# Pacing GpSimd's indirect DMAs in a four-layer graph and expert network: marks of VectorE and ScalarE, and pairs of waited scratch writes

## The edit

The scatters of the sort become 150 and wait for `rows_made` instead of `moved`; layer one's gathers get a second wait per group, on a mark of ScalarE; 30 scatters are put ahead of the wait for the end of layer one, and 36 behind it instead of 40. A helper `rest` writes one partition of a scratch tile (`iotai`) twice, and waits for each write. It follows each fourth scatter of one call (the calls of the sort ask for one scatter each, so it never follows there), and each second pair of gathers in the third layer, so every fourth gather.

```diff
+        def rest(e):
+            for _ in range(2):
+                e.memset(iotai[0:1, :].bitcast(FP), 0.0).then_inc(Q.up(), 1)
+                e.wait_ge(*Q.now())
...
         def attr_scatters(e, n):
-            for c in range(recs_next[0], min(EC, recs_next[0] + n)):
+            first = recs_next[0]
+            for c in range(first, min(EC, first + n)):
...
+                if (c - first) % 4 == 3:
+                    rest(e)
                 recs_next[0] = c + 1
...
-                for c in range(190):
-                    if c >= 16:
-                        e.wait_ge(*sort_s.moved.at(2 * (c - 16)))
+                for c in range(150):
+                    e.wait_ge(*sort_s.rows_made.at(min(EC - 1, 13 * c // 5)))
                     attr_scatters(e, 1)
...
                         if g >= GB and j % 2 == 0:
                             e.wait_ge(*half(weighed, 2 * (g - GB) + j // 2))
+                            c = MOVES * (g - FIRST) + 1
+                            if j == 2 and 0 <= c < EC:
+                                e.wait_ge(*sort_d.lanes_made.at(sort_d.act_cols.index(c)))
+                            elif j == 2 and g - 3 < SG:
+                                e.wait_ge(*oht_kept.at(g - 3))
...
+                attr_scatters(e, 30)
                 e.wait_ge(*begun.last)
-                attr_scatters(e, 40)
+                attr_scatters(e, 36)
...
                     gather_rows(e, slot(g), KVTAB, n, kv_in.sem(n))
+                    if n % 2:
+                        rest(e)
```

## The program it belongs to

```python
x = x + L0_gnn(layernorm(x), edge_index)      # layer one: weights exp(-leaky(...)) per edge, sums by src
x = x + L0_ffn(layernorm(x))                  # 32 experts, top 1
x = x + L1_gnn(layernorm(x), edge_attr_8, edge_attr_4, edge_index)   # needs the attributes of each edge
x = x + L1_ffn(layernorm(x))                  # 6 experts, top 2
x = x + L2_gnn(layernorm(x), src, dst)        # attention: softmax over edges of each dst, K and V of src
x = x + L2_ffn(layernorm(x))                  # 8 experts, all used
x = x + L3_gnn(layernorm(x), src, dst)        # attention again
x = x + L3_ffn(layernorm(x))                  # 8 experts, top 2
```

## The kernel as it stood

| | before |
|---|---|
| median of 3 runs | 4719.64 us |
| profiled execution, its time / span | 4729.31 / 4727.6 us |
| TensorE busy | 3693.2 us (78%) |
| VectorE busy | 3212.5 us (68%) |
| ScalarE busy | 2681.5 us (57%) |
| GpSimd busy | 2596.5 us (55%) |
| mean granted TensorE clock | 0.877 of full speed |

### One profiled run, no edit

The page is one execution under the profiler, slowest core; times in us unless marked ns, Lnnn a source line. Parts: engine busy times, 40 slices in busy tenths (PEclk is TensorE's granted clock), DMA queues, the critical chain, the costliest instruction groups (busy, mean ns, idle before and its releaser), DMA issues.

```text
span 4727.6 us, 74255 instructions
## 1 busy us (share of the span) xinstructions
PE 3693.2 (78%) x19152; PEld 2475.2 (52%) x19152; DVE 3212.5 (68%) x8314; ACT 2681.5 (57%) x8902; POOL 2596.5 (55%) x2641
## 2 busy tenths in 40 slices
PE   6879999542799999877667777689999956666665
PEld 2347777531444444667445555456655544445554
DVE  9986888443599999775788888633333446666653
ACT  6856998321588888634357777632333246656422
POOL 5777777477788888145176666330000057777244
PEclk9989999676799999888888988899999977777688
DMA  3024444542333334234376666500000033343434
GB/s 136 22 60 106 106 106 106 71 115 79 81 91 91 92 91 89 39 109 126 106 193 177 178 178 178 139 1 1 14 14 18 0 100 101 100 101 101 52 120 146
DMA packets 278819, 441.36 MB, mean 93 GB/s; under 512 B 114083, under 2 KB 192781, under 8 KB 278157
## 3 DMA queue, kind: packets, MB, share of 16 engines
q0 software_dynamic: 124624, 331.70, 28.0%
q1 hardware_dynamic: 147230, 98.37, 7.3%
q10 hardware_dynamic: 6560, 6.55, 0.4%
HBM read 368.84 MB, written 67.60 MB: 92 GB/s over the span
## 4 chain that ended last, share of the span: by engine, by line
PE 44%; DVE 19%; POOL 15%; issue 11%; DMA 5%; ACT 4%; DVEq 2%; SPq 0%; ACTq 0%; POOLq 0%
PE PB L1998 7%; PE PB L3144 7%; PE PB L2528 5%; POOL bigt L1023 4%; POOL RECS L359 4%; POOL bigt L2646 4%; PE PB L3128 4%; PE PB L2008 2%; PE PB L1574 2%; DVE XNT L2919 2%; PE PB L726 2%; DMA bigt<-HTAB,bigt 2%; DMA bigt<-ZTAB,DO 2%; ACT bigt L717 1%; PE PB L2020 1%
## 5 line engine op out<-in xcount | busy, mean ns | idle before, releaser
L2528 PE MATMUL PB<-XNT 128*128 128x260 f32 x1760 | 580.4, 466 | 32.0 <-DVE bigt L2500 15.4
L2646 POOL DMA_INDIRECT bigt<-ZTAB,DO x440 | 459.9, 1045 | 168.2 <-issue 120.1
L1970 POOL DMA_INDIRECT bigt<-YTAB,bigt x440 | 479.7, 1090 | 119.3 <-issue 118.8
L359 POOL DMA_INDIRECT RECS<-bigt x391 | 387.3, 991 | 204.2 <-issue 78.6
L1023 POOL DMA_INDIRECT bigt<-HTAB,bigt x440 | 422.4, 960 | 134.0 <-issue 118.8
L2612 ACT ACTIVATE XNT<-bigt 128x65 f32<-128x65 f32 x1768 | 446.1, 335 | 0.0
L717 ACT ACTIVATE bigt<-bigt 128x128 f16<-128x128 f16 x1214 | 373.9, 388 | 79.4 <-DVE bigt L690 78.5
L2646 POOL DMA_INDIRECT bigt<-KVTAB,DO x296 | 287.3, 971 | 228.9 <-DMA KVTAB<-bigt 83.9
L2528 PEld LDWEIGHTS PB<-XNT 128*128 128x128 f32 x1760 | 361.1, 227 | 90.7 <-DVE XNT L2408 19.0
L1998 PE MATMUL PB<-bigt 128*128 128x512 f32 x880 | 399.5, 595 | 3.0 <-DVE bigt L2186 3.0
L2068 ACT ACTIVATE bigt<-bigt 128x64 f32<-128x64 f32 x1320 | 327.5, 334 | 83.3 <-DVE bigt L2167 83.3
(11 more groups left out here) (490 smaller groups left out, 9473.5 us busy)
## 6 DMA issues: line engine op xcount, KB each, us to landing
bigt<-YTAB,bigt POOLq DMA_INDIRECT x552
bigt<-SRT SPq DMA_DIRECT2D x56, 128.0 KB, 2.9
OUTS<-bigt SPq DMA_DIRECT2D x56, 128.0 KB, 2.2
SRT<-bigt SPq DMA_DIRECT2D x11, 640.0 KB, 9.9
bigt<-HTAB,bigt POOLq DMA_INDIRECT x440, 2.8
bigt<-ZTAB,DO POOLq DMA_INDIRECT x440, 2.8
KVTAB<-bigt SPq DMA_DIRECT2D x25, 258.0 KB, 2.3
YTAB<-bigt SPq DMA_DIRECT2D x10, 640.0 KB, 10.0
```

The source lines that it names most:

```text
L359: e.indirect_dma_start(out=RECS, out_offset=bass.IndirectOffsetOnAxis(ap=APOS[:, c:c + 1].bitcast(U32), axis=0), in_=ATTR[:, piece % 2, k, ...
L1970: e.indirect_dma_start(out=Gt[:, g % GB, j, :], out_offset=None, in_=YTAB, in_offset=bass.IndirectOffsetOnAxis(ap=SO[:, g * G + j:g * G + ...
L2528: m = e.matmul(self.PV[n % len(self.PV)], self.OH[:, g % 2, j, :], self.msg[:, g % 2, j, :], start=(k == 0), stop=(k == self.H - 1))
L2646: e.indirect_dma_start(out=dst[:, j, :], out_offset=None, in_=table, in_offset=bass.IndirectOffsetOnAxis(ap=DO[:, g * G + j:g * G + j + 1] ...
```

## On the chip

New time over old: 1.0094, so slower.

The changed kernel takes 4762.42 us (median of 7 runs, 4759.47 to 4768.67) against 4719.48 us (median of 8 runs): 42.9 us or 0.91% slower by the medians. The ratio over the runs of both kernels is 1.0094, 95% interval 1.0082 to 1.0105, so the loss is clear of the noise.

The account below looks back on a forecast made before the run. GpSimd's own queue was taken to bound the kernel up to the second graph layer's first edge loop. Scatters 13, pairs 26, earlier start -3 summed to +36 us; forecast 4754 us, 8 times in 10 between 4725 and 4772.

Parts of the forecast that it names:

- GpSimd's queue is the limit there: Up to the second graph layer's first edge loop, GpSimd's own queue binds, scatters 1.27 us apart; added work moves the loop.
- 52 pairs at 0.5 us, 26 us in sum: From 908 us on, 9 + 29 + 14 pairs of waited writes behind scatters add 26 us, at an estimated 0.5 us each.
- 10 more scatters, 13 us, less 3 us for an earlier layer one: From 908 us on, 211 scatters instead of 201 add 13 us; layer one's gathers starting earlier take off 3 us.
- The marks ahead of layer one's gathers cost nothing: Layer one: added waits on ScalarE's marks cost nothing, as gathers hardly wait beyond issue and ScalarE runs ahead.
- The third layer's 110 pairs at 0, with a risk of 10 us: Third layer: pairs take 55 us of GpSimd's time, counted 0 given 228.9 us idle, with up to 10 us risk.
- The other side, smoother gathers and a better clock outweighing a cheap pair: Third layer's loop and layer one: smoother descriptors outweigh 0.3 us pairs, about 4700 us; chance of faster by over 0.2% 0.12.

## Looking back

### Why the prediction was right, and where its terms were off

The main cause of the 42.9 us is that GpSimd's own instructions set the end of the stretch from layer one's end to the second graph layer's loop, and the change puts more of them there: 14 more scatters behind the first row scatter, and 43 pairs of waited scratch writes (a pair is one call of `rest`). That part of the stretch grew from 269.1 to 306.7 us. Without any of the pairs the changed kernel took 4732.57 us, 13.8 us more than the kernel before; with those behind the scatters alone it was 37.0 us slower; with all of them 42.9 us. So the new split of the scatters (150 in the sort, 30 ahead of layer one's end and 36, 116 and 59 behind it, instead of 190, none, 40, 116 and 45) with its marks is worth 13.8 us, the pairs behind the scatters 23.2 us and the pairs of the third layer 5.9 us. Each of the three times has an interval of 5 to 6 us to either side, so the last difference alone is not clear of noise; the traces bear it out with a loop that is 3.8 us longer.

- **GpSimd's queue is the limit there: right, but for the first seventh of the stretch.** Before, the scatters stood 1.27 us apart with nothing but issue between them. From the first row scatter to the last attribute scatter it took 269.1 us; ten more scatters (pairs out, 40 ahead of the row scatters) made it 281.3 us, 14 more 286.4 us, 14 more and 43 pairs 306.7 us. Each instruction counted once. Ahead of the first row scatter, though, the changed kernel's chain is the expert layer's router on TensorE and VectorE.
- **52 pairs at 0.5 us, 26 us in sum: the size was near, the count was not.** In the trace a pair adds 0.44 us between two scatters, and the 43 pairs behind the first row scatter added 20.3 us, 0.47 each. The other 9 stand ahead of it, where GpSimd had 4.91 us to wait for VectorE, and added nothing that the traces show. By the times, all of them are worth 23.2 us, which doesn't differ from 20.3 beyond the noise.
- **10 more scatters, 13 us, less 3 us for an earlier layer one: the net of 10 us was low, it measured 13.8 us.** Two steps failed. Counting 36 against 40 scatters ahead of the row scatters as a gain of 5 us took GpSimd for the only limit; with 36 it stood idle for 4.91 us until VectorE had the rows' places, so the 14 scatters moved behind them counted nearly in full. With 40 there and no pairs, the kernel was 10.6 us slower than before instead of 13.8. And the 3 us by which layer one's gathers began earlier were lost on the way: at its last gather about 1 us was left (858.2 us before, 857.0 to 857.8 in the kernels with the new split), and at layer one's end nothing sure, 905.5 to 909.4 us with the new split against 907.5 to 908.2 us with the front of the kernel before. Layer one's end is set by VectorE's last results, which GpSimd awaited for 49.05 us before.
- **The marks ahead of layer one's gathers cost nothing: no run takes them out alone.** The traces fit it: those gathers were busy for 420.8 us against 422.4, and of the 10 us more of idle time 7.2 stood ahead of the first gather and 3.6 were waits for VectorE. That ScalarE runs ahead of the marks could not be read from the row that the prediction names; the changed kernel shows it, with waits of 0.3 us each.
- **The third layer's 110 pairs at 0, with a risk of 10 us: this term was mis-sized.** They cost 5.9 us on the changed kernel, and 10.9 us when they alone were added to the kernel before. The 228.9 us of idle time that stood ahead of the gathers of one buffer were no measure of slack: 83.9 us of them were the wait ahead of the very first gather and 51.8 us plain issue. The waits for VectorE's messages in the loop, 99.4 us, were what could be used up, and with 110 pairs at up to 0.74 us (81 us) they were nearly used up, 11.1 us being left. What slack could not hide is the loop's start and end. With pairs from the start on TensorE had done 114 instead of 120 edge products after 50 us. And in the middle GpSimd lost its lead over the products, which costs nothing until the last gathers: when the first 30 groups had no pairs, TensorE was on time for 600 us, GpSimd then had 33 gathers left instead of 28, and the last stretch took 49.6 instead of 45.0 us. VectorE's waits for landing gathers over the whole loop were 9.6 to 11.7 us in the four kernels without these pairs and 14.7 to 20.7 us in the four with them. Why the loop lost 3.8 us in the changed kernel but 8.7 us with the same pairs on the kernel before stays open.
- **The other side, smoother gathers and a better clock outweighing a cheap pair: it didn't come.** The granted clock of the third layer's loop, behind its first 50 us, rose from 0.89 to 0.95 in the changed kernel, and the loop was still 3.8 us longer.

The prediction's sum is 36 us; its forecast, 4754 us, stands 34.5 us above the time before, some 1.5 us lower without a reason given. Against the 42.9 us measured the sum had 3 us too much for the scatters' pairs, 4 us too little for the split and 6 us too little for the third layer. Its closeness is in part luck, as pairs were counted where they cost nothing and the third layer's were counted at nothing. Of the 42.9 us the two traces show 33.8 at the last scatter, 37.6 at the last gather of the fourth graph layer and 34 at the end, as the last expert layer differs by 3.6 us the other way. The rest is that the profiled execution before was 9.8 us above its median, the one after 1.0.

### What to carry to other kernels

Where an engine's queue runs back to back for hundreds of microseconds, every instruction put into it costs its full start-to-start distance (1.27 us for a scatter here), and even a pair of scratch writes of one partition costs 0.44 us; count instructions between the two waits that bound the stretch. When work is moved within such a queue, check each wait that it crosses: taking work away ahead of a wait for another engine gained nothing here, adding it behind the wait cost in full. And slack in a loop is the sum of its waits for others, without issue time and without the one long wait ahead of the loop. It hides added work only in the middle: look at the start, where the buffers fill, and at the end, where the lead of the gathers decides.

### What the hardware showed beyond that

A pair of writes costs more where the next gather waits for other engines' marks. In the third layer's loop, in the changed kernel's timeline of GpSimd:

```profile
2443.14 0.94 POOL L2660 DMA_INDIRECT bigt<-KVTAB,DO  x1 [0.30 <-issue]
2444.39 0.95 POOL L2660 DMA_INDIRECT bigt<-KVTAB,DO  x1 [0.31 <-issue]
2445.33 0.45 POOL L346 MEMSET iotai<- 1x128 f32 x2
2446.38 0.95 POOL L2660 DMA_INDIRECT bigt<-KVTAB,DO  x1 [0.60 <-POOL iotai L346]
```

From gather to gather 1.25 us without and 1.99 us with a pair, so 0.74 us for it, against 0.44 behind a scatter. The write is the same 0.45 us; the gap behind it is 0.60 instead of 0.28 us. The waits of the next gather start to be handled only once the pair's own wait is over, where ahead of a plain gather they hide behind the gather before; that is an inference from the gaps.

TensorE's clock rose, and the loop was no shorter. Equal stretches of the third layer's loop, before and after (us, busy time and count of TensorE, weight loads, VectorE, ScalarE and GpSimd, granted clock, DMA share, GB/s):

```profile
2408.40:2608.40 200.00, 146.88 (x1093) 111.42 (x1094) 174.78 (x362) 141.73 (x497) 131.08 (x137) 0.89 0.67 182
2608.40:2808.40 200.00, 148.50 (x1112) 113.00 (x1112) 175.84 (x358) 145.39 (x509) 128.93 (x134) 0.90 0.65 177
```

```profile
2442.30:2642.30 200.00, 142.29 (x1103) 108.17 (x1102) 176.97 (x364) 142.79 (x502) 144.59 (x204) 0.94 0.67 180
2642.30:2842.30 200.00, 141.62 (x1108) 108.51 (x1109) 175.84 (x361) 145.15 (x510) 144.94 (x201) 0.94 0.66 178
```

The mean of 0.94 mixes TensorE's two levels with less of the lower one than 0.89 did; TensorE did as many products in 142 instead of 148 us of each 200. VectorE, busy for 175 to 177 us of each 200, worked just as long. That the clock bought nothing isn't shown: with the same pairs the loop took 653.8 us at a clock of 0.90 when the scatters were split as before, and 653.7 us at 0.93 when these pairs alone were added to the kernel before, against 648.8 us at 0.95 here (each clock read from 50 to 600 us into the loop). No run changes the clock alone.

A scatter can be held up by an instruction of VectorE. In the changed kernel without any pairs one scatter took 2.41 us instead of 0.97, first GpSimd's and then VectorE's timeline:

```profile
948.63 0.97 POOL L366 DMA_INDIRECT RECS<-bigt  x1 [0.31 <-issue]
949.90 2.41 POOL L366 DMA_INDIRECT RECS<-bigt  x1 [0.30 <-issue]
952.62 0.96 POOL L366 DMA_INDIRECT RECS<-bigt  x1 [0.30 <-issue]
```

```profile
948.69 0.99 DVE L274 TENSOR_TENSOR bigt<-bigt 128x800 f32<-128x800 f32 x1
949.71 1.82 DVE L277 TENSOR_TENSOR_SCAN bigt<-ones,bigt 128x800 f32<-128x800 f32 x1
```

The scatter began 0.19 us into a scan with two inputs in SBUF and ended 0.78 us after it; it took 1.44 us longer than its neighbours. The same comes back around this scan (1.82 to 1.85 us) in the seven other traces: the scatter that began inside it ended 0.78 or 0.79 us after the scan's end each time, whether it had begun 0.2 us into it (2.39 to 2.41 us long) or 1.1 to 1.3 us into it (1.36 to 1.49 us). Where a scatter began at the same instant as the scan, in two of the traces, it took its usual 0.97 us. The Trainium skill (SBUF — State Buffer, SBUF: two separate sides) says that VectorE and GpSimd share a pair of ports by an exclusive lock, and that a VectorE operation with two SBUF inputs contends for it only with a GpSimd operation that reads SBUF. The ends at a fixed distance behind the scan fit it; no run here takes the scan away.
